# Two staging buffers for routed groups, and their copies issued by ScalarE

### What is the reference?

```python
h = relu(layernorm(x))
row, col = src, dst                      # the edges come sorted by dst
msg = concatenate([h[col], edge_attr], axis=1)
msg = relu(msg @ W1a + b1a) @ W1b + b1b
summed = segment_sum(msg, row, num_segments=6250)
counts = segment_sum(ones, row, num_segments=6250)
agg = summed / maximum(counts, 1.0)[:, None]
out = x + relu(concatenate([h, agg], axis=1) @ W2a + b2a) @ W2b + b2b
```

### What does the change do?

`staged` becomes a list of two buffers, used in turn by group number, the second in memory of its own. A semaphore for each buffer counts the landed copies, and the first eviction of a group waits for the copies of the group two before. The function `skew` moves from the sync engine to ScalarE: after the sixth eviction of a group ScalarE waits for that eviction's end and issues the copies on its own DMA queue. VectorE waits for both semaphores before it reads a set of six groups. The sync engine's last loads wait for the first sum of the last six groups in place of the copies. To stay within the number of semaphores, `digit_step` is folded into `lane_step`; this acts ahead of the loop.

```diff
-SKEWED_UP_TO = tuple(16 * sum(len(skews(k)) for k in range(g)) for g in range(DENSE + 1))
+def landed_copies(g, slot):
+
+    return 16 * sum(len(skews(k)) for k in range(slot, g, 2))
...
-        staged = loop_words(0, n_staged).bitcast(bf16).rearrange("p (x c) -> p x c", c=RW)
+        staged = [a.bitcast(bf16).rearrange("p (x c) -> p x c", c=RW) for a in (loop_words(0, n_staged), sb("staged", [P, n_staged])[:])]
...
-        skewed, x_back = sems("skewed x_back")
+        skewed = [sem(f"skewed{slot}") for slot in range(2)]
+        x_back = sem("x_back")
...
-                def skew(t):
-
-                    sp.wait_ge(routed_ready, done(t.times(len(FILLS), len(FILLS))))
-                    macro = t.base // MACRO % 2
-                    for q, first, last, to in skews(t.base):
-                        lanes = slice(q * PLACES, (q + 1) * PLACES)
-                        sp.dma_start(routed[lanes, macro, to:to + last - first, :, :].rearrange("p x b c -> p (x b c)"),
-                                     staged[lanes, first * BLOCKS:last * BLOCKS, :].rearrange("p x c -> p (x c)")).then_inc(skewed, 16)
...
                     if routes:
                         refill(DN, t.plus(1))
-                        skew(t)
...
-                sp.wait_ge(skewed, SKEWED_UP_TO[DENSE])
+                sp.wait_ge(summing, done(BUCKETS * (DENSE - MACRO) + 1))
...
-                            if f == 0 and t.base:
-                                act.wait_ge(skewed, SKEWED_UP_TO[t.base])
-                            nc.scalar.activation(staged[:, 2 * f:2 * f + 2, :], bank, ACT.Copy).then_inc(routed_ready, 1)
+                            if f == 0 and t.base > 1:
+                                act.wait_ge(skewed[t.mod(2)], landed_copies(t.base, t.mod(2)))
+                            nc.scalar.activation(staged[t.mod(2)][:, 2 * f:2 * f + 2, :], bank, ACT.Copy).then_inc(routed_ready, 1)
...
+                    def skew(t):
+
+                        act.wait_ge(routed_ready, done(t.times(len(FILLS), len(FILLS))))
+                        for q, first, last, to in skews(t.base):
+                            lanes = slice(q * PLACES, (q + 1) * PLACES)
+                            act.dma_start(routed[lanes, t.base // MACRO % 2, to:to + last - first, :, :].rearrange("p x b c -> p (x b c)"),
+                                          staged[t.mod(2)][lanes, first * BLOCKS:last * BLOCKS, :].rearrange("p x c -> p (x c)")
+                                          ).then_inc(skewed[t.mod(2)], 16)
...
                                 keep_routed(t, f)
+                            if fit:
+                                skew(t)
...
-                    dve.wait_ge(skewed, SKEWED_UP_TO[(macro.base + 1) * MACRO])
+                    for slot in range(2):
+                        dve.wait_ge(skewed[slot], landed_copies((macro.base + 1) * MACRO, slot))
```

More of the change, by code:

```diff
@@ L428, in gnn_kernel @@
         high_ready, mid_ready, low_ready = sems("high_ready mid_ready low_ready")
-        lane_step, bias_ready, place_step, digit_step = sems("lane_step bias_ready place_step digit_step")
+        lane_step, bias_ready, place_step = sems("lane_step bias_ready place_step")
         hot_ready, z_ready, split_ready, zsum_ready = (sems(f"{n}_s {n}_d") for n in ("hot", "z", "split", "zsum"))
@@ L702, in _ @@
                 pool.wait_ge(lane_step, 9)
[L703 to L707, removed]
+                nc.gpsimd.tensor_scalar(digits[:, :, :, 0], by_tile(bucket_b), -float(UNITS), None, ALU.mult).then_inc(lane_step, 1)
+                nc.gpsimd.tensor_scalar(digits[:, :, :, 1], by_tile(lane), P - 1.0, 1.0, ALU.min, ALU.add).then_inc(lane_step, 1)
+                pool.wait_ge(lane_step, 11)
+                nc.gpsimd.tensor_tensor(digits[:, :, :, 0], digits[:, :, :, 0], by_tile(column), ALU.add).then_inc(lane_step, 1)
+                nc.gpsimd.tensor_tensor(digits[:, :, :, 1], digits[:, :, :, 1], by_tile(over), ALU.add).then_inc(lane_step, 1)
                 pool.wait_ge(low_ready, done(NTURNS))
@@ L1405, in fast @@
                     step(nc.vector.tensor_tensor(pos, pos, place, ALU.add))
-                    dve.wait_ge(digit_step, 4)
+                    dve.wait_ge(lane_step, 13)
                     slots(Count(0))
@@ L1496, in general @@
                     dve.wait_ge(place_step, PLACED)
-                    dve.wait_ge(digit_step, 4)
+                    dve.wait_ge(lane_step, 13)
                     step(nc.vector.memset(oh1[:], 0.0))
                     step(nc.vector.memset(words(0, n_routed), 0.0))
-                    step(nc.vector.memset(loop_words(0, n_staged), 0.0))
                     step(nc.vector.memset(loop_words(first_oh2, n_oh2), 0.0))
```

### What does the profiler show before the change?

One profiled execution on the slowest core, in us unless ns is written; L12 is line 12 of the kernel. 1 busy time (PEld: TensorE's weight loads), 2 busy tenths in 40 slices (PEclk: granted clock), 3 DMA queues, 4 the chain that ended last, 5 costly groups with the idle time before them and its releaser, 6 DMA issues. The chain is left out here.

```text
span 1495.1 us, 64007 instructions
## 1 busy us (share of the span) xinstructions
PE 1254.7 (84%) x26084; PEld 1188.2 (79%) x26084; DVE 1298.6 (87%) x4459; ACT 644.6 (43%) x1429; POOL 1057.6 (71%) x702
## 2 busy tenths in 40 slices
PE   3555889889889889888889889899988989888867
PEld 3455789888888889888878779888878889888765
DVE  7886799897889889897989789899989999798787
ACT  6234444444445344444444444444534444344305
POOL 3978786775758686676868586686868668586724
PEclk9778999999999999998999999999999999899999
DMA  5769788886879798796978687787978878787552
GB/s 158 273 163 193 159 181 166 168 171 145 166 152 185 164 183 169 158 189 133 187 161 175 152 173 170 157 178 171 188 151 185 169 161 193 139 189 142 104 160 81
DMA packets 243297, 249.02 MB, mean 167 GB/s; under 512 B 151959, under 2 KB 192664, under 8 KB 241848
## 3 DMA queue, kind: packets, MB, share of 16 engines
q1 hardware_dynamic: 154744, 217.80, 53.5%
q0 software_dynamic: 88256, 27.10, 23.0%
HBM read 140.75 MB, written 31.76 MB: 115 GB/s over the span
## 5 line engine op out<-in xcount | busy, mean ns | idle before, releaser
L733 POOL DMA_INDIRECT sums<-vv,sidx x606 | 969.7, 1600 | 373.2 <-DVE sidx L1222 180.7
L1693 PE MATMUL rank_ps<-area,loop 128*128 128x65 bf16 x17640 | 660.6, 196 | 7.8 <-DVE loop L1248 4.7
L1693 PEld LDWEIGHTS rank_ps<-area,loop 128*128 128x128 bf16 x17640 | 636.6, 100 | 11.1 <-DVE loop L1248 5.8
L1678 PE MATMUL rank_ps<-r_d,oh 128*128 128x196 bf16 x2880 | 387.0, 262 | 165.1 <-ACT loop L973 155.7
L973 ACT ACTIVATE loop<-rank_ps 128x392 bf16<-128x392 f32 x720 | 346.4, 497 | 265.3 <-DMA area<-loop 183.3
L1248 DVE TENSOR_SCALAR loop<-iota,local 128x512 bf16<-128x512 int16 (+1 forms) x1440 | 438.5, 372 | 4.2
L1678 PEld LDWEIGHTS rank_ps<-r_d,oh 128*128 128x128 bf16 x2880 | 237.9, 101 | 209.6 <-ACT loop L973 181.9
L1231 DVE TENSOR_SCALAR oh<-iota,rank 128x384 bf16<-128x384 int16 x960 | 255.9, 337 | 15.0 <-PE rank_ps L1678 15.0
L951 ACT ACTIVATE r_d<-z_ps 128x512 f32<-128x512 f32 x258 | 154.5, 599 | 142.2 <-PE z_ps L1648 118.5
L962 ACT ACTIVATE vv<-c_ps 128x396 f32<-128x396 f32 x101 | 50.6, 501 | 282.0 <-PE c_ps L1667 276.2
L1256 DVE TENSOR_TENSOR dense<-rank_ps,dense 128x260 f32<-128x260 f32 x240 | 102.1, 426 | 74.7 <-PE rank_ps L1693 74.1
(11 more groups left out here) (208 smaller groups left out, 848.5 us busy)
## 6 DMA issues: line engine op xcount, KB each, us to landing
area<-loop SPq DMA_DIRECT2D x420, 147.0 KB
ids_s<-ids SPq DMA_DIRECT2D x202, 192.0 KB
et_d<-in_e_t SPq DMA_DIRECT2D x120, 256.0 KB
ids_d<-ids SPq DMA_DIRECT2D x120, 256.0 KB
et_s<-in_e_t SPq DMA_DIRECT2D x101, 192.0 KB
sums<-vv,sidx POOLq DMA_INDIRECT x606
sums<-dense POOLq DMA_DIRECT2D x4, 1625.0 KB
area<-loop SPq DMA_DIRECT2D x40, 110.2 KB
```

The costliest lines, as they stand in the source:

```text
L733: nc.gpsimd.indirect_dma_start(out=sums[t][:, :], out_offset=bass.IndirectOffsetOnAxis(ap=index, axis=0), in_=rows, in_offset=None, comput ...
L1678: ins = nc.tensor.matmul(l1_ps[f % 2][:, i * RW:(i + 1) * RW], oh1[:, k, block * P:(block + 1) * P], halves(DN, t)[:, k, :], start=k == si ...
L1693: ins = nc.tensor.matmul(l2_ps[h][:, u * W:u * W + w], oh2[h][:, g % MACRO, u * P:(u + 1) * P], rows[:, PARTS[r]:PARTS[r] + w], start=g % ...
```

### How long did it take before?

| what | value |
|---|---|
| median of 3 runs | 1493.0 us (1477.75 to 1494.9) |
| profiled execution | 1496.89 us |
| its span | 1495.1 us |
| busy VectorE (DVE) | 1298.6 us (87%) |
| busy TensorE (PE) | 1254.7 us (84%) |
| busy GpSimd (POOL) | 1057.6 us (71%) |
| busy ScalarE (ACT) | 644.6 us (43%) |
| DMA queue of hardware transfers | 217.80 MB, 53.5% of 16 engines' span |
| mean granted TensorE clock | 0.943 |

### What was expected?

VectorE was taken as the next limit: 74 us of waits for sums plus 37 us at boundaries bound the gain at 111 us; two thirds, 75 us, gave 1418 us, 8 times in 10 between 1375 and 1465.

### Did it help?

The kernel now needs 3.8% less time.

| kernel | median us | range us |
|---|---|---|
| before, in the comparison of the two | 1488.16 | 1477.75 to 1494.9 |
| after | 1430.67 | 1427.56 to 1432.78 |

The ratio is 0.9618 with a 95% interval of 0.9551 to 0.9685: faster by 57.5 us. The span of the profiled execution falls from 1495.1 to 1428.4 us, by 66.7 us. The instructions are the same in number and length to within a per cent (VectorE is busy for 1298.6 us before, 1297.8 after), so the time comes out of waits.

The account below looks back on a forecast made before the run.

Parts of the forecast that it names:

- The ring of waits: Main loop: ScalarE's 183.3 us wait for the single buffer's copies; nearly all of TensorE's 155.7 us behind ScalarE should go.
- Not all of that would reach the end: Main loop: VectorE is the next limit, with 155 us idle, so the gain is bounded by its waits.
- its first share: VectorE's loop waits for late sums of TensorE, 74.1 us, should largely vanish.
- The copies would land sooner at the boundaries: After each sixth group, copies start sooner: up to 1.84 us back at each of 20 boundaries, 37 us.
- The issue on ScalarE would cost nothing: In each group, four copies' issue, 2.82 us, fits ScalarE's 2.56 us idle before the combine matmuls almost exactly; counted as nothing.
- a bound of 111: Most the loop could gain: 74 us of VectorE's waits for sums plus 37 us at the boundaries.
- The boundary term: The 37 us of VectorE's waits for the last copies of each sixth group, out of 63.7 us.
- the sums: The 74 us of VectorE's waits for TensorE's late sums, counted as gained in the loop.
- The allowance of 36 us: Only two thirds of 111 us taken, for uneven groups and TensorE waiting for VectorE at the boundaries.
- The way to the other side: Issue holds ScalarE 5 us, not 2.8: evictions 2.3 us late, 276 us over 120 groups, ending near 1530 us; slower had 0.06.

### Why was the prediction right, and where a step of it missed?

**The main cause.** The kernel became faster because the second staging buffer opens the ring between ScalarE's first eviction of a group and the landing of the copies of the group before. With the second buffer alone, the sync engine still issuing, the kernel took 1413.86 us against 1487.5 before; with the new issue alone, one buffer and ScalarE's queue, it took 1551.23. VectorE is the fullest engine, and with the second buffer alone its waits for TensorE's sums fell from 74.1 to 18.1 us and those for the copies at the boundaries from 63.7 to 37.3. So the buffer carries all of the gain, and the move of the issue to ScalarE takes 16.8 us of it back (1430.67 - 1413.86).

**The ring of waits would go: right.** ScalarE stood 183.3 us for copies before and has no such wait after; TensorE's 155.7 us behind ScalarE fell to 14.4.

**Not all of that would reach the end, as VectorE is the next limit: right, and the size of its first share was too high.** The forecast gave 74 us for VectorE's waits for late sums; they fell from 74.1 to 23.5 us, by 50.6. (It set the 74.1 us against the idle time of the loop; in the loop's stretch alone these waits were 66.0 us.) VectorE's wait of 15.0 us for TensorE to be done with the one-hots for the routing went as well, which the forecast left out. That TensorE would come to wait for VectorE at the boundaries was right: it waits 34.8 us for VectorE's one-hots, where it was 4.7.

**The copies would land sooner at the boundaries, up to 37 us: wrong, and this is the term that was mis-sized.** A boundary is the end of each set of six groups, where VectorE needs every copy of the set. VectorE's wait there fell by 8.7 us (63.7 to 55.0). The price of 37 us came from one ordinary group in which the sync engine started 1.84 us late. At the boundaries it had started 0.28 us behind the last eviction in the mean, and ScalarE starts 0.03 us behind it, so 0.25 us was to be had. And the seven copies landed later, not sooner: VectorE started 8.61 us behind the last eviction's end, 7.34 before. Its wait fell all the same because it now comes to the boundary later behind that eviction, 5.86 us where it was 4.15. With the second buffer alone the copies started later than before, 1.00 us behind the eviction, and VectorE's wait still fell to 37.3 us. So the sooner start gave nothing that shows. The delay lies behind the last issue, 3.67 us to VectorE's start where it was 2.00. With the sync engine issuing, its next refills stand behind the copies in program order; with ScalarE issuing, the sync engine is free and sends them beside the copies. When the refills were held there until the copies had landed, with the issue still on ScalarE's queue, the 3.67 us became 2.06, VectorE's wait 30.0 us, and the kernel took 1404.52 us. The Trainium skill says in "DMA: Bandwidth & Descriptors", section "Issuing engines are not separate DMA queues", that transfers started by different engines run on the same 16 DMA engines and interleave; the traces agree, with these 3.67 and 2.06 us. The Trainium skill says in the same section that issuing from several engines saves only the time to initiate a DMA, "usually small relative to the DMA itself". For one copy the traces agree, with about 0.6 us of issue and 2.00 to 3.67 us from the last issue to VectorE's start. Seven issues in a row, though, took 4.92 us, more than the 3.67 us behind them. With four of the seven on the sync engine and three on ScalarE they took 3.49 us and the kernel 1392.92 us; that kernel's refills also come later, and the two effects were not separated.

**The issue on ScalarE would cost nothing: right in ordinary groups, not at the boundaries.** The forecast compared four copies, 2.82 us, with a gap of 2.56 us. The mean distance between VectorE's starts from the second to the sixth of the six groups (first 19 of the 20 sets) is 10.34 to 10.43 us with ScalarE's issue and 10.29 to 10.47 with the sync engine's, so the four fit. A boundary group has seven copies. With these alone moved back to the sync engine, and ScalarE issuing the rest, the kernel took 1407.6 us, against 1413.86 with the sync engine issuing all: the whole cost lay there, and it came through the landing of the copies. That ScalarE itself is held (74.3 us of idle time in its issuing) showed no price of its own: in all five kernels with two buffers the span less VectorE's wait at the boundaries is the same to 2.4 us (times of the profiled executions, in us):

| kernel with two buffers | span | VectorE's boundary wait | difference |
|---|---|---|---|
| full change | 1428.4 | 55.0 | 1373.4 |
| sync engine issues all | 1409.9 | 37.3 | 1372.6 |
| sync engine issues the boundary copies | 1402.2 | 31.2 | 1371.0 |
| ScalarE issues all, refills held at the boundary until the copies have landed | 1402.2 | 30.0 | 1372.2 |
| boundary copies on both queues, four by the sync engine and three by ScalarE | 1387.4 | 14.3 | 1373.1 |

**The sum.** 75 us were forecast, two thirds of a bound of 111, and 57.5 measured, in the forecast range. The boundary term was too high by 28 us and the sums by 23, and the 15.0 us of the one-hots had been left out; the three together leave an excess of about 37 us. The allowance of 36 us, for uneven groups and for TensorE's waits, took up nearly all of that without naming its causes, so that the number came this close is in part luck.

**The way to the other side**, ScalarE held for 5 us by every issue, did not come: four copies took 2.71 us on it in the mean. The 5 us exist, but only in one group of six.

### What carries over to other kernels?

A buffer that is filled, copied out and filled again is a ring: look for the wait of the writer for the copy's landing, and price a second buffer by the idle time of the next limiting engine, not by the wait that goes. Moving a copy's issue to another engine's queue may not only start it sooner; here it also freed the old queue to send its next loads beside the copy, which made the copies land later (3.67 us behind the last issue in place of 2.00). So look at what that queue was holding back. Price a step at the place where it lies on the path: the group at the boundary had seven copies, not four, and started them 0.28 us behind the eviction, not 1.84 as in the ordinary one that was read.

### What did the runs show of the hardware that was not expected?

- One copy of at most 147 KB takes about 0.6 us to issue, on the sync engine (median 592 ns) as on ScalarE (612 ns), so seven in a row took about 5 us (4.92 to 5.31 us in the means of the kernels that issue them from one queue). Split over the two queues they took 3.49 us in the mean, and the kernel took 1392.92 us, the fastest measured here.
- The seven copies of a boundary needed 3.67 us behind their last issue with refills beside them and 2.06 us without, from the same queue.
- With one buffer, the sooner issue by ScalarE brought the four copies of an ordinary group no sooner to land (7.11 us behind the eviction, 6.94 before), and the kernel took 63.7 us more (1551.23 against 1487.5). VectorE's wait at the boundaries makes up 26.6 us of that; the rest is not explained.
